# Turning five quantised inputs through two free PSUM banks, one round earlier

## The chip, the cores and the metric

The kernel runs on one core of a Trainium2 chip. The metric is the device time of one execution in microseconds (us), compared as the median of several executions. TensorE (PE in the profile) multiplies and transposes, VectorE (DVE) works elementwise and reduces, ScalarE (ACT) evaluates functions and copies, GpSimd (POOL) works elementwise and cannot reach PSUM, SyncE (SP) issues the transfers. The engines run their own instruction streams in program order and wait for each other on semaphores.

## The reference, cut to what matters

```
x = x + tanh(g_xattn[0]) * L0_xattn(layernorm(x), ctx, mask, mask)     # 16 heads of 8 channels
x = x + tanh(g_ffn[0])   * L0_ffn(layernorm(x))                        # quantised, 256 -> 1024 -> 256
x = x + tanh(g_xattn[1]) * L1_xattn(layernorm(x), ctx, ctx)
x = x + tanh(g_ffn[1])   * L1_ffn(layernorm(x))                        # 8 experts, best 2

def _act_quant(x):                              # inside L0_ffn, per token (row)
    scale = 127.0 / clip(max(abs(x)), 1e-5)
    return clip(round(x * scale), -128, 127) / scale
def _bitlinear(x, w, b):
    return einsum('bsd,hd->bsh', act_quant(x), weight_quant(w)) + b
h = gelu(bitlinear(x, w1, b1)); return bitlinear(h, w2, b2)
```

There are 8 batches of 128 tokens with 256 features. The change concerns the seam between the first attention and the first feed-forward layer: each batch's attention result is added to x, the row is normalised, scaled by 127 over its largest magnitude and rounded, and then has to be turned (transposed) so that TensorE can multiply it with the weights.

## The kernel before, in words

Everything is written out by hand: each engine's stream is a loop over rounds `i`, and inside a round over places (`u` from 0 to 7 on PE and ACT, `k` from 0 to 15 on DVE). Two tables keyed by (round, place) say where a batch's input is quantised on DVE (`QUANTISE_X`) and where it is turned on PE and evacuated by ACT (`TURN_X`). Nothing plans at run time; an instruction that is not ready holds up all that stands behind it on its engine.

The first attention is pipelined over rounds. DVE takes row maxima of scores (L806) from three PSUM banks, 0 to 2, in rounds 2 to 9. PE computes the scores again with the maximum taken off (L1184), ACT exponentiates them (L581), PE weighs the values (L1213), ACT copies the weighed values and sums out (`evac_oz`, L603), PE swaps the sums of heads into place through bank 7 (`swap_sums`, L1230), DVE takes reciprocals of the sums (`recip_sums`, L822), and POOL gates, scales and adds the result to x in five instructions (`attn_out`, L432 to L439). DVE then takes mean and variance (`stats_x0`, L785, L786) and POOL the reciprocal root (`rstd_of`, L394, L395).

Rounds 10 and 11 are the last of this loop (`LAST` is 11). They have no row maxima any more, so banks 0 to 2 are free in them. In these two rounds stand, on DVE, the clipping of the second weights (L839), the reciprocals of batches 5 and 6, the statistics of batches 4, 5 and 6 and the quantisations of batches 0 to 6. The reciprocals of batch 7 come last, and behind them the feed-forward layer begins with `hidden` (L930).

`quantise_x(b)` is five DVE instructions, each waiting for the one before: normalise (L789), largest magnitude (L853), two of one column (L843, L844), and round into one of two buffers `xr[b % 2]` (L858; the profile calls it rest). For b of 2 or more the last one waits until batch b-2 is turned. `turn_x(b)` is two transposes into bank 7 (L1242), `evac_x(b)` one ACT instruction that copies the bank to bf16 (L620). `up(b)` is the first product of the feed-forward layer; it uses banks 0 and 1 for even and 4 and 5 for odd batches, and stands on PE behind round 11.

Bank 7 is shared by `swap_sums`, the turned maxima, the projections of v and `turn_x`. So before the change a turn waits for the reciprocals (`z_recip`), for the evacuation of v (`v_evac`) and for the evacuation of the turn before it (`a_bf`).

Of the kernel before, what the change touches and what calls it, by code (L numbers as in the profile page):

```python
# [6 lines left out]
def gated_cross_attention_blocks(nc, x_in, ctx_in, mask_rows, mask_cols, g_xattn, g_ffn,  # L7
# [10 lines left out]
    ALU, ACT, AX = mybir.AluOpType, mybir.ActivationFunctionType, mybir.AxisListType  # L18

    NB, T, F = x_in.shape  # L20
    P = 128
# [9 lines left out]
    ROUND = 12582912.0  # L31
# [47 lines left out]
    with stack:  # L79
        def sb(name, shape, dt=f32):  # L80
            return stack.enter_context(nc.sbuf_tensor(name, shape, dt))

        def sem(name):
            return stack.enter_context(nc.semaphore(name))

        PS = stack.enter_context(nc.psum_tensor("PS", [P, 8, 512], f32))


        ident = sb("ident", [P, P])
# [74 lines left out]
        xr = rest[:, :].rearrange("p (a f) -> p a f", a=2)  # L164
        ozs = sb("ozs", [P, 2 * F])
        xq = sb("xq", [P, NB, FC, P], bf16)
# [51 lines left out]
        S = {n: sem(n) for n in names}  # L218
# [21 lines left out]
        LAST = NB + 3  # L240
# [7 lines left out]
        def pair_at(i, u, behind):  # L248
# [3 lines left out]

        QUANTISE_X = {(LAST - 1, 11): 0, (LAST - 1, 12): 1, (LAST, 3): 2, (LAST, 4): 3, (LAST, 5): 4,
                      (LAST, 10): 5, (LAST, 14): 6}
        TURN_X = {(LAST, 2): 0, (LAST, 3): 1, (LAST, 5): 2, (LAST, 6): 3, (LAST, 7): 4}

        def bcast(ap1d, n):
            return ap1d.partition_broadcast(n)  # L260
# [285 lines left out]
        def _(act):  # L546
# [27 lines left out]
            def exps(b, u):  # L574
                pairs = NP * b + u
                if pairs >= 4:
                    act.wait_ge(S["o_ps"], pairs // 2 * 2 - 2)
                for e in (1, 0):
                    n = 2 * pairs + 1 - e
                    act.wait_ge(S["t_ps"], n + 1)  # L580
                    act.activation(prob[:, u % 4, 2 * F * e:2 * F * (e + 1)], PS[:, RING + n % RING, :],  # L581
                                   ACT.Exp, scale=SCALE0).then_inc(S["prob_ready"], 1)
# [34 lines left out]
            def evac_x(b):  # L617

                act.wait_ge(S["a_ps"], b + 1)
                act.activation(xq[:, b, :, :].rearrange("p c t -> p (c t)"), PS[:, 7, 0:F], ACT.Copy, bias=-ROUND)\  # L620
                    .then_inc(S["a_bf"], 1)

            for i in range(LAST + 1):
                for u in range(NP):
                    at = pair_at(i, u, FIRST)
                    if at:
                        exps(*at)
                    if (i, u) in TURN_X:
                        evac_x(TURN_X[i, u])
                    if i < NB and u == 0:  # L630
                        evac_q(i)
                    if i < NB and u == k_place(i):
                        evac_k(i)
                    at = pair_at(i, u, FIRST + 2)
                    if at and at[1] == NP - 1:
                        evac_oz(at[0])
                    if i < NB and u == k_place(i) + 2:
                        middle_parts(i)
                    if i == NB and u == 1:
                        evac_weight_sums()  # L640
                    if 3 <= i < NB + 3 and u == MAXIMA_PLACE:
                        evac_maxima(i - 3)
                    if 3 <= i < NB + 3 and u == V_PLACE:
                        evac_v(i - 3)
                    if i == LAST - 1 and u in (0, 1):
                        narrow_weights(w1f, w1q, u, "w1_clip", "w1_done")
# [50 lines left out]
            for i in range(NB + 3):  # L697
                if 1 <= i <= NB:
                    gelu(i - 1)
                if i >= 3:  # L700
                    evac_h(i - 3)
                if i in (2, 3, 4):
                    evac_x(NB + i - 5)
                if i == NB + 1:
                    evac_t(0)
                    spread_k_a(0)
# [68 lines left out]
        def _(dve):  # L775
# [59 lines left out]
            def clip_weights(src, rounded, done):  # L835

                dve.wait_ge(S[rounded], 1)
                src = src[:, :, :].rearrange("p a b -> p (a b)")
                dve.tensor_scalar(src, src, ROUND + 1.0, ROUND - 1.0, ALU.min, ALU.max).then_inc(S[done], 1)  # L839
# [6 lines left out]
            def quantise_x(b):  # L846

                dve.wait_ge(S["rstd1"], b + 1)
                if b == 0:
                    dve.wait_ge(S["split_ready"], NB)  # L850
                    dve.wait_ge(S["q_ps"], NB)
                link(normalise(1, b, xn[:, b % 2, :]))
                link(dve.tensor_reduce(amax[:, b, 0:1], xn[:, b % 2, :], AX.X, ALU.max, apply_absolute_value=True))  # L853
                scales(amax[:, b, :]).then_inc(S["a_scales"], 1)
                dve.wait_ge(S["a_scales"], b + 1)
                if b >= 2:
                    dve.wait_ge(S["a_ps"], b - 1)
                dve.tensor_scalar(xr[:, b % 2, :], xn[:, b % 2, :], amax[:, b, 3:4], ROUND, ALU.mult, ALU.add)\  # L858
                    .then_inc(S["a_round"], 1)
# [17 lines left out]
            for i in range(NB + 5):  # L877
# [5 lines left out]
                for k in range(16):  # L883
# [10 lines left out]
                    if i == 10 and k == 8:  # L894
                        clip_weights(w2f, "w2_round", "w2_clip")
                    if (i, k) in QUANTISE_X:
                        quantise_x(QUANTISE_X[i, k])
                    if k == 2 and 6 <= i <= LAST:
# [203 lines left out]
        def _(pe):  # L1102
# [26 lines left out]
            def project_v(b):  # L1129
                pe.wait_ge(S["m_rows"], b + 1)  # L1130
                if b >= 3:
                    pe.wait_ge(S["z_recip"], b - 2)
                if b == 0:
                    pe.wait_ge(S["ld_v"], 32)
                for st in range(2):
                    mm = pe.matmul(PS[:, 7, st * P:(st + 1) * P], cs[:, b, st * P:(st + 1) * P], wv[:, :],
                                   start=True, stop=True)
                mm.then_inc(S["v_ps"], 1)
# [94 lines left out]

            def turn_x(b):
                pe.wait_ge(S["a_round"], b + 1)
                if b == 0:
                    pe.wait_ge(S["v_evac"], NB)
                pe.wait_ge(S["z_recip"], NB if b >= NB - 3 else NB - 1)
                if b:
                    pe.wait_ge(S["a_bf"], b)  # L1240
                for c in range(FC):
                    mm = pe.transpose(PS[:, 7, c * P:(c + 1) * P], xr[:, b % 2, c * P:(c + 1) * P], ident[:, :])  # L1242
                mm.then_inc(S["a_ps"], 1)

            for i in range(LAST + 1):
                for u in range(NP):
                    if u == 0 and i < NB:
                        project_q(i)
                    if u == k_place(i) and i < NB:
                        project_k(i)  # L1250
                    at = pair_at(i, u, FIRST)
                    for e in range(2):
                        scores((i - 2, 2 * u + e) if 2 <= i < NB + 2 else None, at, e)
                    at = pair_at(i, u, FIRST + 2)
                    if at:
                        weigh_values(*at)
                    if i == NB and u == 1:
                        sum_over_partitions()
                    if 3 <= i < NB + 3 and u == MAXIMA_PLACE:
                        turn_maxima(i - 3)  # L1260
                    if i >= 5 and u == (0 if i == LAST else Z_PLACE):
                        swap_sums(i - 5)
                    if 3 <= i < NB + 3 and u == V_PLACE:
                        project_v(i - 3)
                    if (i, u) in TURN_X:
                        turn_x(TURN_X[i, u])


            def up(b):
                pe.wait_ge(S["a_bf"], b + 1)  # L1270
                if b == 0:
                    pe.wait_ge(S["w1_done"], 2)
                    pe.wait_ge(S["s_max"], 16 * NB)
                if b == 1:
                    pe.wait_ge(S["prob_ready"], 2 * NP * NB)
                if b >= 2:
                    pe.wait_ge(S["h_lin"], b - 1)
                for hh in range(2):
                    for c in range(FC):
                        mm = pe.matmul(PS[:, 4 * (b % 2) + hh, :], xq[:, b, c, :], w1q[:, c, hh * 512:(hh + 1) * 512],  # L1280
                                       start=(c == 0), stop=(c == FC - 1))
                mm.then_inc(S["h_ps"], 1)
# [226 lines left out]
```

## Time and profile before

| | before |
|---|---|
| median of 3 runs | 358.35 us (356.70 to 358.82) |
| the profiled execution's own time | 359.93 us |
| its span, first to last instruction | 358.1 us |
| mean granted TensorE clock | 0.966 of full speed |
| busy: PE / DVE / ACT / POOL | 285.4 / 284.8 / 191.7 / 122.4 us |
| round 10 up to the last reciprocals but one | 143.0 to 153.6 us of the span |
| from there to the first `hidden` | 153.6 to 168.7 us |
| feed-forward layer on DVE | 168.7 to 201.0 us |

The span leaves out 1.8 us of the profiled execution's own time, which was itself 1.6 us above the median of the runs. Every start time below counts from the span's first instruction. PE and DVE are each busy for 80% of the span, so the mean does not tell which of them sets the end; a stage has to be read by itself.

### The profile page before, as it was taken

Reading aid. Unit: us, or ns where it says so; the run is one execution under the profiler, and the core shown is the slowest. Engines: PE = TensorE matmul, PEld = TensorE weight load, DVE = VectorE, ACT = ScalarE, POOL = GpSimd, SP = SyncE. Lnnn points to the kernel's source line nnn. Section 1 sums busy time; section 2 is a strip of 40 time slices with the busy share of each in tenths; the row PEclk is TensorE's granted clock in tenths of the full one; section 3 lists DMA queues with packets and bytes.
Section 4 is the critical chain, followed back from the end, with each engine's and each line's share of the span. In section 5 each row is a group of like instructions: output and inputs, shape, how many; then the busy total and the mean of one; then the engine's idle time right before and its main releaser. Section 6 shows DMA issues by size and latency. Waiting matters only on the chain.

```text
span 358.1 us, 6078 instructions
## 1 busy us (share of the span) xinstructions
PE 285.4 (80%) x2072; PEld 140.8 (39%) x2082; DVE 284.8 (80%) x559; ACT 191.7 (54%) x335; POOL 122.4 (34%) x196
## 2 busy tenths in 40 slices
PE   2449598779787788894795758798887899999994
PEld 1212233334243333331364534455556544444441
DVE  2478777978779989688999795989894687888885
ACT  3401168767788748875564465566665153333331
POOL 2580404174563717854578731222211000000000
PEclk9999999999999969999899998999999889999998
DMA  5696584737755000003300300000000000000000
GB/s 149 185 308 210 137 249 168 221 124 230 220 177 147 5 4 2 4 2 114 122 1 1 120 0 0 2 2 2 1 2 0 2 1 1 15 15 26 19 15 30
DMA packets 34950, 27.14 MB, mean 76 GB/s; under 512 B 3000, under 2 KB 34248, under 8 KB 34664
## 3 DMA queue, kind: packets, MB, share of 16 engines
q1 hardware_dynamic: 34920, 26.75, 24.4%
q8 instruction: 17, 0.28, 0.3%
q14 instruction: 13, 0.11, 0.1%
HBM read 19.27 MB, written 8.20 MB: 77 GB/s over the span
## 4 chain that ended last, share of the span: by engine, by line
PE 40%; DVE 25%; DMA 11%; issue 10%; ACT 7%; SPq 6%; POOL 1%; ACTq 0%; DVEq 0%; POOLq 0%
PE PS L1417 16%; DMA maxima<-mrows 4%; DMA qk_rows<-parts 4%; PE PS L1213 4%; PE PS L1184 4%; DVE m L806 3%; ACT wide L581 3%; DVE m L973 3%; DVE qst L974 3%; PE PS L1335 3%; SPq L267 3%; DVE amax L936 3%; PE PS L1460 2%; PE PS L1364 2%; DMA qst<-maxima 2%
## 5 line engine op out<-in xcount | busy, mean ns | idle before, releaser
L806 DVE TENSOR_REDUCE m<-PS 128x2 f32<-128x512 f32 x128 | 80.1, 681 | 17.6 <-PE PS L1152 17.0
L581 ACT ACTIVATE wide<-PS 128x512 f32<-128x512 f32 x128 | 68.5, 595 | 29.3 <-PE PS L1184 29.1
L1152 PE MATMUL PS<-kst,qst 64*128 64x256 bf16 x256 | 48.7, 313 | 8.0 <-DMA kst<-qk_rows 5.8
L1184 PE MATMUL PS<-qst,kst 64*128 64x256 bf16 x256 | 42.2, 284 | 15.3 <-DVE m L806 7.5
L1213 PE MATMUL PS<-wide,vz 128*32 128x256 f32 x512 | 42.7, 406 | 1.7 <-ACT ozs L603 1.4
L758 ACT ACTIVATE hr<-hr 128x512 f32<-128x512 f32 x32 | 20.2, 631 | 41.4 <-DVE hr L1037 41.3
L1417 PE MATMUL PS<-w1f,xt 128*128 128x512 f32 x64 | 34.6, 624 | 0.0
L1417 PE MATMUL PS<-w2f,xt 128*128 128x512 f32 x64 | 33.9, 612 | 0.0
L1184 PEld LDWEIGHTS PS<-qst,kst 64*128 64x128 bf16 x256 | 16.8, 96 | 42.4 <-ACT wide L581 19.2
L1037 DVE TENSOR_TENSOR hr<-PS,wide 128x512 f32<-128x512 f32 x32 | 22.1, 690 | 10.2 <-PE PS L1417 8.9
L1081 DVE SCALAR_TENSOR_TENSOR acc<-hr,gates,acc 128x256 f32<-128x256 f32 x56 | 26.9, 481 | 1.2
L712 ACT ACTIVATE qst<-qst 128x1024 f32<-128x1024 f32 x16 | 16.9, 1053 | 19.4 <-DVE qst L974 19.4
L973 DVE TENSOR_REDUCE m<-PS 128x8 f32<-128x1024 f32 x16 | 19.5, 1221 | 8.2 <-PE PS L1335 8.2
L1152 PEld LDWEIGHTS PS<-kst,qst 64*128 64x128 bf16 x256 | 17.3, 100 | 19.3 <-DVE m L806 10.0
L403 POOL TENSOR_TENSOR rest<-nat,parts 128x512 f32<-128x512 f32 x8 | 9.2, 1155 | 42.2 <-ACT parts L568 32.4
L394 POOL TENSOR_SCALAR var_eps<-mv 128x1 f32<-128x1 f32 x32 | 8.5, 265 | 40.6 <-DVE mv L786 40.2
L1364 PE MATMUL PS<-ident,qst 128*128 128x128 f32 x128 | 17.0, 276 | 5.8 <-ACT wide L719 5.4
L785 DVE BATCH_NORM_STATS2 stats<-xs 128x6 f32<-128x256 f32 x32 | 13.3, 416 | 9.1 <-DMA xs<-in_x 8.7
L974 DVE TENSOR_TENSOR qst<-PS,m 128x1024 f32<-128x1024 f32 x16 | 19.6, 1224 | 0.6
L719 ACT ACTIVATE wide<-PS 128x1024 f32<-128x1024 f32 x16 | 16.4, 1027 | 5.9 <-PE PS L1364 5.9
L1417 PEld LDWEIGHTS PS<-w2f,xt 128*128 128x128 f32 x64 | 12.7, 199 | 16.4 <-issue 16.4
L395 POOL TENSOR_TENSOR rstd<-var_eps,power 128x1 f32<-128x1 f32 x32 | 18.3, 571 | 2.7
(141 smaller groups left out, 529.9 us busy)
## 6 DMA issues: line engine op xcount, KB each, us to landing
qst<-qk_rows SPq DMA_DIRECT2D x7, 512.0 KB, 4.1
kst<-qk_rows SPq DMA_DIRECT2D x7, 512.0 KB, 5.8
qk_rows<-parts SPq DMA_DIRECT2D x8, 384.0 KB, 2.7
qk_rows<-parts SPq DMA_DIRECT2D x8, 256.0 KB, 3.1
qk_rows<-parts SPq DMA_DIRECT2D x8, 128.0 KB, 3.3
gate_mask<-in_mask_rows SPq DMA_DIRECT2D x1, 1024.0 KB, 7.7
w1f<-in_w_t SPq DMA_DIRECT2D x1, 1024.0 KB, 7.9
w2f<-in_w_t SPq DMA_DIRECT2D x1, 1024.0 KB, 8.1
```

The lines of the kernel that those rows point to most:

```text
L581: act.activation(prob[:, u % 4, 2 * F * e:2 * F * (e + 1)], PS[:, RING + n % RING, :], ACT.Exp, scale=SCALE0).then_inc(S["prob_ready"], 1)
L758: act.activation(he[:, n % 2, :], hb[:, n % 2, :], ACT.Gelu_apprx_tanh).then_inc(S["e_gelu"], 1)
L806: dve.tensor_reduce(m32[:, :, e, pr], PS[:, n % RING, :].rearrange("p (w s) -> p w s", w=2), AX.X, ALU.max, negate=True).then_inc(S["s_max ...
L973: link(dve.tensor_reduce(m1[:, b % 2, hf, :], s, AX.X, ALU.max))
L974: dve.tensor_tensor(dif[:, b % 2, hf * NH2:(hf + 1) * NH2, :], s, m1[:, b % 2, hf, :].unsqueeze(2).broadcast_to([P, NH2, P]), ALU.subtract)\
L1037: dve.tensor_tensor(hb[:, n % 2, :], PS[:, n % 4, :], eb[:, 512 * c:512 * (c + 1)], ALU.add)\
L1081: dve.scalar_tensor_tensor(out=acc[:, b % 2, :], in0=h, scalar=g, in1=acc[:, b % 2, :], op0=ALU.mult, op1=ALU.add).then_inc(S["e_acc"], 1)
L1152: mm = pe.matmul(PS[:, n % RING, tt * F:(tt + 1) * F], qst[head, z, pr, tt * P:(tt + 1) * P], kst[head, z, pr, :], start=True, stop=True)
L1184: mm = pe.matmul(PS[:, RING + n % RING, st * F:(st + 1) * F], kst[head, z, pr, st * P:(st + 1) * P], qst[head, z, pr, :], start=True, stop ...
L1213: mm = pe.matmul(PS[32 * j:32 * j + 32, 6, what * F:(what + 1) * F], w[:, c0:c0 + 32], p, start=(g == 0), stop=(g == 7), skip_group_check= ...
L1364: mm = pe.transpose(PS[:, 4 + h // 4, (h % 4) * P:(h % 4 + 1) * P], dif[:, b % 2, hf * NH2 + h, :], ident[:, :])
L1417: mm = pe.matmul(PS[:, q, :], xt[:, b, c, :], ew[c][:, 2 * q:2 * q + 2, :].rearrange("p e d -> p (e d)"), start=(c == 0), stop=(c == FC - 1))
```

## The change

The first two turns move from round 11 to round 10, and the turns of batches 0 to 4 leave bank 7 for banks 0 and 1 in alternation. The quantisations of batches 0 to 3 move forward with them. The turns in round 11 no longer wait for the reciprocals, and a turn waits for the evacuation of the batch before the last instead of the last. `up` of batch 0 now waits for five evacuations instead of one, since it writes banks 0 and 1.

```
-        QUANTISE_X = {(LAST - 1, 11): 0, (LAST - 1, 12): 1, (LAST, 3): 2, (LAST, 4): 3, (LAST, 5): 4,
+        QUANTISE_X = {(LAST - 1, 3): 0, (LAST - 1, 4): 1, (LAST - 1, 9): 2, (LAST - 1, 14): 3, (LAST, 3): 4,
                       (LAST, 10): 5, (LAST, 14): 6}
-        TURN_X = {(LAST, 2): 0, (LAST, 3): 1, (LAST, 5): 2, (LAST, 6): 3, (LAST, 7): 4}
+        TURN_X = {(LAST - 1, 5): 0, (LAST - 1, 7): 1, (LAST, 2): 2, (LAST, 3): 3, (LAST, 5): 4}
+        TURNED_EARLY = len(TURN_X)
+
+        def turn_bank(b):
+            return b % 2 if b < TURNED_EARLY else 7
...
-                act.activation(xq[:, b, :, :].rearrange("p c t -> p (c t)"), PS[:, 7, 0:F], ACT.Copy, bias=-ROUND)\
+                act.activation(xq[:, b, :, :].rearrange("p c t -> p (c t)"), PS[:, turn_bank(b), 0:F], ACT.Copy, bias=-ROUND)\
...
             def turn_x(b):
                 pe.wait_ge(S["a_round"], b + 1)
-                if b == 0:
+                if b < TURNED_EARLY:
+                    pe.wait_ge(S["s_max"], 16 * NB)
+                    if b >= 2:
+                        pe.wait_ge(S["a_bf"], b - 1)
+                else:
                     pe.wait_ge(S["v_evac"], NB)
-                pe.wait_ge(S["z_recip"], NB if b >= NB - 3 else NB - 1)
-                if b:
+                    pe.wait_ge(S["z_recip"], NB)
                     pe.wait_ge(S["a_bf"], b)
                 for c in range(FC):
-                    mm = pe.transpose(PS[:, 7, c * P:(c + 1) * P], xr[:, b % 2, c * P:(c + 1) * P], ident[:, :])
+                    mm = pe.transpose(PS[:, turn_bank(b), c * P:(c + 1) * P], xr[:, b % 2, c * P:(c + 1) * P], ident[:, :])
...
             def up(b):
-                pe.wait_ge(S["a_bf"], b + 1)
+                pe.wait_ge(S["a_bf"], max(b + 1, TURNED_EARLY))
```

How the change moves instructions on DVE in round 10. Lines of the changed kernel are 4 higher here: L793 to L862 is a quantisation, L843 with w2f the clipping, L826 the reciprocals, L789 and L790 statistics. Before, from the statistics of batch 4 on:

```order
L785 BN_STATS stats<-xs 128x6
L786 BN_AGGR mv<-stats 128x2
L839 TENSOR_SCALAR w2f<-w2f 128x2048
L789 TENSOR_SCALAR xn<-xs,mv,rstd 128x256
L853 TENSOR_REDUCE amax<-xn 128x1
L843 TENSOR_SCALAR amax<-amax 128x1
L844 RECIPROCAL amax<-amax 128x1
L858 TENSOR_SCALAR rest<-xn,amax 128x256
L822 RECIPROCAL recip_z<-PS 128x256
```

With the change, from the rounding of batch 1's input on:

```order
L862 TENSOR_SCALAR rest<-xn,amax 128x256
L843 TENSOR_SCALAR w2f<-w2f 128x2048
L793 TENSOR_SCALAR xn<-xs,mv,rstd 128x256
L857 TENSOR_REDUCE amax<-xn 128x1
L847 TENSOR_SCALAR amax<-amax 128x1
L848 RECIPROCAL amax<-amax 128x1
L862 TENSOR_SCALAR rest<-xn,amax 128x256
L826 RECIPROCAL recip_z<-PS 128x256
L793 TENSOR_SCALAR xn<-xs,mv,rstd 128x256
```

So the reciprocals of batch 5 had one quantisation ahead of them in round 10 and one between them and the reciprocals of batch 6; they now have three ahead (batches 0, 1, 2) and one behind (batch 3). In round 11, the quantisations between the reciprocals of batch 6 and the statistics of batch 6 are now those of batches 4 and 5; they were those of batches 2, 3, 4 and 5.

On PE, the end of round 10 and the start of round 11. L1230 is the swap of sums, L1242 a turn (L1234 and L1249 in the changed kernel). Before:

```order
L1230 MATMUL PS<-ozs,swap_z 128x256 x2
L1184 MATMUL PS<-qst,kst 128x256 x4
L1213 MATMUL PS<-wide,vz 32x256 x4
L1184 MATMUL PS<-qst,kst 128x256 x4
L1213 MATMUL PS<-wide,vz 32x256 x4
L1184 MATMUL PS<-qst,kst 128x256 x4
L1213 MATMUL PS<-wide,vz 32x256 x4
L1230 MATMUL PS<-ozs,swap_z 128x256 x2
```

With the change:

```order
L1234 MATMUL PS<-ozs,swap_z 128x256 x2
L1249 MATMUL PS<-ident,rest 128x128 x2
L1188 MATMUL PS<-qst,kst 128x256 x4
L1217 MATMUL PS<-wide,vz 32x256 x4
L1188 MATMUL PS<-qst,kst 128x256 x4
L1217 MATMUL PS<-wide,vz 32x256 x4
L1249 MATMUL PS<-ident,rest 128x128 x2
L1188 MATMUL PS<-qst,kst 128x256 x4
L1217 MATMUL PS<-wide,vz 32x256 x4
L1234 MATMUL PS<-ozs,swap_z 128x256 x2
```

Two turns stand between the two swaps of sums where none stood. On ACT the evacuation of batch 1's turn comes ahead of the copy of the attention's weighed values of batch 6 (`evac_oz`), which PE waits for before it weighs the values of batch 7.

## Rows read from the trace of the kernel before

**Rows 1.** First part of the page: engine, busy us (share of the span), instructions.
```profile
PE 285.4 (80%) x2072; PEld 140.8 (39%) x2082; DVE 284.8 (80%) x559; ACT 191.7 (54%) x335; POOL 122.4 (34%) x196
```
**Rows 2.** Busy time by stretch: length, busy of each engine (instructions), granted clock, DMA.
```profile
143.00:153.60 10.60, 9.67 (x96) 4.15 (x90) 6.65 (x15) 8.62 (x18) 7.38 (x11) 1.00 0.02 5
153.60:168.70 15.10, 10.92 (x97) 4.23 (x96) 13.33 (x32) 10.54 (x19) 7.71 (x13) 1.00 0.11 34
168.70:201.00 32.30, 22.74 (x148) 15.44 (x150) 31.37 (x62) 18.12 (x22) 23.85 (x40) 0.95 0.19 60
```
**Rows 3.** Waits of DVE from 143 to 203 us: total us, times, longest.
```profile
DVE recip_z L822 <- PE PS L1230: 3.6, 2, 2.4
DVE xn L789 <- POOL rstd L395: 1.0, 1, 1.0
```
**Rows 4.** Timeline of DVE: start us, us, instruction, [idle before it, who ended it].
```profile
143.62 1.20 DVE L839 TENSOR_SCALAR w2f<-w2f 128x2048 f32<-128x2048 f32 x1
144.73 0.41 DVE L789 TENSOR_SCALAR xn<-xs,mv,rstd 128x256 f32<-128x256 f32 x1
...
148.79 1.76 DVE L822 RECIPROCAL recip_z<-PS 128x256 f32<-128x256 f32 x1 [2.41 <-PE PS L1230]
150.47 0.32 DVE L789 TENSOR_SCALAR xn<-xs,mv,rstd 128x256 f32<-128x256 f32 x1
...
153.61 1.76 DVE L822 RECIPROCAL recip_z<-PS 128x256 f32<-128x256 f32 x1 [1.23 <-PE PS L1230]
155.28 0.37 DVE L785 BATCH_NORM_STATS2 stats<-xs 128x6 f32<-128x256 f32 x1
...
157.66 0.82 DVE L789 TENSOR_SCALAR xn<-xs,mv,rstd 128x256 f32<-128x256 f32 x1
...
160.02 0.89 DVE L789 TENSOR_SCALAR xn<-xs,mv,rstd 128x256 f32<-128x256 f32 x1
...
162.05 0.41 DVE L789 TENSOR_SCALAR xn<-xs,mv,rstd 128x256 f32<-128x256 f32 x1
...
163.60 0.42 DVE L785 BATCH_NORM_STATS2 stats<-xs 128x6 f32<-128x256 f32 x1
...
165.24 0.43 DVE L789 TENSOR_SCALAR xn<-xs,mv,rstd 128x256 f32<-128x256 f32 x1 [1.00 <-POOL rstd L395]
...
167.00 1.74 DVE L822 RECIPROCAL recip_z<-PS 128x256 f32<-128x256 f32 x1
168.67 2.37 DVE L930 SCALAR_TENSOR_TENSOR wide<-PS,inv,b 128x1024 f32<-128x1024 f32 x2
```
**Rows 5.** Timeline of POOL, same columns.
```profile
143.79 1.10 POOL L394 TENSOR_SCALAR var_eps<-mv 128x1 f32<-128x1 f32 x1 [0.68 <-DVE mv L786]
...
160.03 0.73 POOL L439 TENSOR_TENSOR xs<-xs,attn 128x256 f32<-128x256 f32 x1
164.34 0.23 POOL L394 TENSOR_SCALAR var_eps<-mv 128x1 f32<-128x1 f32 x1 [3.58 <-DVE mv L786]
```
**Rows 6.** Timeline of PE, same columns.
```profile
155.70 0.44 PE L1242 MATMUL PS<-ident,rest 128*128 128x128 f32 x2
156.07 0.40 PE L1184 MATMUL PS<-qst,kst 64*128 64x256 bf16 x4
...
162.19 0.44 PE L1242 MATMUL PS<-ident,rest 128*128 128x128 f32 x2 [0.68 <-DVE rest L858]
...
163.59 1.13 PE L1230 MATMUL PS<-ozs,swap_z 128*128 128x256 f32 x4
```
**Rows 7.** Timeline of ACT, same columns.
```profile
149.17 2.07 ACT L581 ACTIVATE wide<-PS 128x512 f32<-128x512 f32 x4 [1.02 <-PE PS L1184]
...
156.17 0.38 ACT L620 ACTIVATE xq<-PS 128x256 bf16<-128x256 f32 x1
```
**Rows 8.** Normalising and rounding on DVE in all: count, ns min/median/max.
```profile
L789 DVE TENSOR_SCALAR xn<-xs,mv,rstd x8: 318/421/889, 144.7 to 174.2; 128x256 f32<-128x256 f32 x8
L858 DVE TENSOR_SCALAR rest<-xn,amax x8: 354/443/736, 146.0 to 175.7; 128x256 f32<-128x256 f32 x8
```

## The prediction, made before the changed kernel ran

> **What bounds the kernel now.** The first part of the page shows PE and DVE both busy for 80% of the span [rows 1], which leaves open who sets the end, so I read by stretch. In the busy time by stretch, the reader is to look at the DVE column: 6.65 of 10.60 us in round 10, then 13.33 of 15.10 us up to the first `hidden`, then 31.37 of 32.30 us through the feed-forward layer [rows 2]. From 153.6 us on DVE is the engine that has no time left; before that it has 3.95 us free. The granted clock is 1.00 in both stretches that the change touches, so PE's durations there are at 2.4 GHz. The waits of DVE name the free time: 3.6 us behind the swap of sums, in two pieces, and 1.0 us behind POOL's reciprocal root [rows 3].
>
> The timeline of DVE puts it in order [rows 4]. Round 10: clipping at 143.62, quantisation 0 at 144.73, then 2.41 us idle until the reciprocals of batch 5 (148.79), quantisation 1 (150.47), and 1.23 us idle until the reciprocals of batch 6 (153.61). Round 11: statistics of batch 5 (155.28), quantisations 2 to 5 without a pause, and only at 163.60 the statistics of batch 6. Then 1.00 us idle for POOL, quantisation 6 (165.24), the reciprocals of batch 7 (167.00) and `hidden` (168.67).
>
> The important sight is between 155.28 and 163.60. The statistics of batch 6 need x of batch 6, and POOL had written it by 160.03 + 0.73 = 160.76 [rows 5]. DVE got to them 2.8 us later, because quantisations 2 to 5 stand ahead of them in its queue. All that follows hangs on these statistics: POOL's root, quantisation 6, the reciprocals of batch 7, `hidden`.
>
> **The change, part by part.**
>
> *Quantisations 2 and 3 leave round 11 on DVE.* One takes 163.60 - 162.05 = 1.55 us when POOL is still, and 162.05 - 160.02 = 2.03 or 160.02 - 157.66 = 2.36 us beside it [rows 4]. What is left between the statistics of batches 5 and 6 is about 0.5 + 2 x 2.0 = 4.5 us of DVE work, against 160.8 - 155.28 = 5.5 us that POOL needs for batch 6. So DVE will now wait for POOL there, and the statistics start with x of batch 6: 163.60 - 160.8 = **2.8 us** released. More is not to be had, since POOL's chain begins with the statistics of batch 5, behind the reciprocals of batch 6.
>
> *The reciprocals of batch 6 come later.* They start when the swap of sums is done, and I see two ways in which they slip.
> - By PE and ACT. Turn 0 now stands behind the swap of batch 5: 156.07 - 155.70 = 0.37 us of PE [rows 6], and PE is what ACT waits for there (1.02 us idle before the exponentials at 149.17 [rows 7]), so it counts fully. Evacuation 0 (0.38 us [rows 7]) fits into the wait that ACT has anyway. Evacuation 1 stands between ACT's last exponentials of batch 6 and the copy of its weighed values, and PE waits for that copy before it weighs batch 7 and swaps: 0.38 us. Turn 1 itself lies beside ACT's exponentials: nothing. Sum 0.75 us: the reciprocals of batch 6 go from 153.61 to 154.4.
> - By DVE. From 143.62 it does four quantisations (4 x 1.55), the clipping (144.73 - 143.62 = 1.11) and the reciprocals of batch 5 (150.47 - 148.79 = 1.68): 9.0 us, that is 152.6, in time. But POOL is busy for 7.38 of these 10.60 us [rows 2], and normalising and rounding take up to 0.89 and 0.74 us beside it, against 0.41 and 0.35 alone [rows 4, 8]: at worst 4 x 0.87 more, and one POOL instruction of 0.73 before the clipping, 4.2 us in all, that is 156.8. The medians, 0.42 and 0.44 [rows 8], give 0.1 each, and 153.0.
>
> The price therefore lies between 0.75 us and 156.8 - 153.6 = 3.2 us. I take **1.0 us**, near the low end, because three of the five steps meet POOL at most once, and add 0.25 to the PE path for quantisation 3, which runs beside POOL's last two steps of batch 5 and may end just behind the swap.
>
> *Two turns and evacuations leave round 11.* PE and ACT get 2 x 0.37 and 2 x 0.38 us back, and turn 4 no longer waits 0.68 us for quantisation 4 at the round's end [rows 6]. `up` of batch 0 and the swap of batch 7, now at 163.59, come out about where they were; DVE wants that swap at 167.0 - 1.8 = 165.2, so 0.5 us remains after its 1.13 us. Nothing gained, nothing lost.
>
> *The new waits.* `up` 0 waits for five evacuations; turn 4 already stood ahead of it on PE, so only ACT's last 0.38 us is new, and it lies beside the last weighing. The rounding of batch 2 waits for turn 0, which PE has done by about 149.1; DVE gets there at 143.62 + 2 x 1.55 + 1.11 + 1.2 = 149.0: nothing. Behind it in DVE's queue stand the reciprocals of batch 5, and for those POOL and the swap of batch 6 wait; DVE reaches them at 149.4 alone, 0.6 us after they could start. POOL's scaling and x of batch 5 slip with them, but are wanted only at 156. The clipping comes about 3 us later; its reader, ACT, converts the weights after the copy of batch 7, 15 us away. If that cover were gone it would cost these 3 us. No transfer is moved; the load of the expert weights, which waits for that conversion, has the rest of the layer to land.
>
> *Sum.* 2.8 - 1.0 = **1.8 us** off, for the profiled execution 359.93 - 1.8 = 358.1 us. That execution was slower than the median by 1.6 us; on the median of the runs it is 358.35 - 1.8 = **356.55 us**. What the layer behind does with it: DVE is busy for 97% of 168.7 to 201.0 [rows 2], so an earlier `hidden` moves everything behind it.
>
> **The rivals.**
>
> *1. DVE and POOL get in each other's way (slower).* The change puts DVE work into a stretch where POOL is busy for 70% of the time. The trace shows both directions: DVE's 0.41 becomes 0.89 us, and POOL's one-column step took 1.10 us at 143.79, beside the clipping, against 0.23 us at 164.34 [rows 5]. This decides from the point where the reciprocals of batch 6 start later than 153.61 + 2.8 = 156.4; from there on nothing of the gain is left. At the worst values above they start at 156.8: 0.4 us slower, 358.75 us. Halfway, at 155.6, 0.8 us is left, 357.55 us. Against the worst: it needs all nine steps to meet POOL at the worst moment, and the slowest whole quantisation above, 2.36 us, lost 0.81 us by it while others lost 0.5 or nothing.
> The Trainium skill, SBUF — State Buffer, section "Who interferes with whom", has this as an exclusive lock on a port pair shared by VectorE and GpSimd: whoever issues first holds it for the whole instruction and the other is blocked fully. By that rule, a VectorE step could lose a whole GpSimd step of 0.73 us instead of 0.4; as an estimate from the page, eight such steps and the clipping would cost up to 6.6 us, the reciprocals would start at 159.2, and the change would end 2.8 us slower. The trace agrees in kind (0.89 against 0.41 us), not in the size.
>
> *2. The gain is swallowed behind `hidden`.* Before `hidden` DVE's place is taken by another: ACT's table load, or the swap of batch 7. For it: the swap of batch 7 has only about 0.5 us to spare. Against it: DVE does not wait once between 165.24 and 201 [rows 3]. If the swap is 1.5 us late, 0.3 to 0.8 us of gain is left, 357.8 us.
>
> *3. Nothing slips in round 10.* The two copies fit into idle time, and all of 2.8 us is gained: 355.55 us. Against it: PE is busy for 9.67 of 10.60 us there [rows 2].
>
> *4. The change does not do what it says.* Quantisation 2 waits for turn 0, so if PE were late, it could not run ahead. By the times above it is not; 358.3 us.
>
> **How the numbers follow.** Forecast (gain 1.2 to 2.2 us) 0.58; rival 1 0.19, of it 0.04 below nothing; rival 2 0.11; rival 3 0.08; rival 4 0.04. The mechanism's ends are 355.55 and 358.75; the median of three runs is itself uncertain, with 2.1 us between the three shown, so I widen the low end by 0.6 us and the high end only to 358.8, since its outermost case is the rarest: 355.0 to 358.8. A measurement of this kernel tells about 1% from no change, 3.6 us. No mechanism found reaches that on either side, so within 1% gets 0.92; faster 0.05, for a clock granted better by chance; slower 0.03.
>
> **What would show it.** In the profile of the changed kernel: no DVE idle of over 0.5 us before the reciprocals of batch 5; these start at 149.4 to 151, those of batch 6 at 154.4 to 155.0, with the swap still the last releaser; the statistics of batch 6 start at once after POOL's addition, with 0.5 to 1.5 us of DVE idle before them put down to POOL; `hidden` starts at 166.9 instead of 168.67; DVE busy from there as before. It is wrong if the reciprocals of batch 6 follow directly on quantisation 3 at 156 or later (rival 1), if DVE idles before the reciprocals of batch 7 for the swap (rival 2), or if `hidden` is early and the end is not.

## The result, and the profile after

The changed kernel takes 355.40 us, the median of 20 runs (351.77 to 359.16), against 357.63 us for the kernel before (20 runs, 354.52 to 358.82). The ratio is 0.9927, with a 95% interval of 0.9901 to 0.9952: 2.6 us less (1.7 to 3.5), where 1.8 was forecast. The profiled execution took 357.71 us, 2.2 us less than that of before. The ratios leave out runs that lay over 1.5% above the fastest of their kernel, so they are not simply those of the medians; here that is 3 of the 20 after, but below it is 3 of 6 for pool_first and 10 of 14 for no_banks, whose ratios rest on few runs.

The page and the busy time by stretch, same columns as in [rows 1, 2]:

```profile
PE 284.3 (80%) x2082; PEld 141.0 (40%) x2082; DVE 284.6 (80%) x559; ACT 192.0 (54%) x335; POOL 122.3 (34%) x196
...
143.00:153.60 10.60, 9.63 (x86) 4.10 (x86) 9.25 (x25) 8.52 (x19) 6.89 (x10) 0.84 0.01 3
153.60:168.70 15.10, 11.54 (x106) 4.74 (x106) 11.69 (x24) 10.65 (x19) 8.88 (x16) 0.98 0.13 43
168.70:201.00 32.30, 24.48 (x152) 16.44 (x152) 30.75 (x62) 18.43 (x22) 23.58 (x41) 0.90 0.20 66
```

DVE's total is the same to 0.2 us: no work went away, it only moved. In round 10 DVE is now busy for 9.25 us of 10.60, not 6.65. But the granted clock of the first stretch is 0.84, not 1.00: in this execution TensorE ran for some microseconds of round 10 at its lower level, 1.2 GHz (0.50 granted from 145 to 147 us), and the swap of batch 5 came late by that, before anything that the change moves on PE. The second profile of the same kernel, taken later, has 1.00 there. DVE's timeline of the two, first profile:

```profile
150.19 0.35 DVE L862 TENSOR_SCALAR rest<-xn,amax 128x256 f32<-128x256 f32 x1 [0.80 <-PE PS L1249]
150.47 1.75 DVE L826 RECIPROCAL recip_z<-PS 128x256 f32<-128x256 f32 x1
...
155.27 1.76 DVE L826 RECIPROCAL recip_z<-PS 128x256 f32<-128x256 f32 x1 [1.23 <-PE PS L1234]
156.94 0.37 DVE L789 BATCH_NORM_STATS2 stats<-xs 128x6 f32<-128x256 f32 x1
...
162.46 0.43 DVE L789 BATCH_NORM_STATS2 stats<-xs 128x6 f32<-128x256 f32 x1 [0.70 <-POOL xs L443]
...
164.10 0.43 DVE L793 TENSOR_SCALAR xn<-xs,mv,rstd 128x256 f32<-128x256 f32 x1 [1.00 <-POOL rstd L399]
...
165.87 1.75 DVE L826 RECIPROCAL recip_z<-PS 128x256 f32<-128x256 f32 x1
167.53 2.37 DVE L934 SCALAR_TENSOR_TENSOR wide<-PS,inv,b 128x1024 f32<-128x1024 f32 x2
```

Second profile:

```profile
151.40 1.75 DVE L826 RECIPROCAL recip_z<-PS 128x256 f32<-128x256 f32 x1
...
155.52 1.76 DVE L826 RECIPROCAL recip_z<-PS 128x256 f32<-128x256 f32 x1 [0.54 <-PE PS L1234]
...
162.70 0.43 DVE L789 BATCH_NORM_STATS2 stats<-xs 128x6 f32<-128x256 f32 x1 [0.70 <-POOL xs L443]
164.34 0.43 DVE L793 TENSOR_SCALAR xn<-xs,mv,rstd 128x256 f32<-128x256 f32 x1 [1.00 <-POOL rstd L399]
166.11 1.75 DVE L826 RECIPROCAL recip_z<-PS 128x256 f32<-128x256 f32 x1
167.78 2.37 DVE L934 SCALAR_TENSOR_TENSOR wide<-PS,inv,b 128x1024 f32<-128x1024 f32 x2
```

The reader is to see the wait that is new, 0.70 us, and who ends it: the statistics of batch 6 now start with POOL's last addition, where before they started behind quantisation 5 without any wait [rows 4]. From the start of the reciprocals of batch 6 to `hidden` it is 12.26 us in both profiles of the change, and 168.67 - 153.61 = 15.06 us before: 2.80 us less.

The swaps of sums on PE, first profile of the change, then the second:

```profile
148.74 1.13 PE L1234 MATMUL PS<-ozs,swap_z 128*128 128x256 f32 x4
...
154.10 1.13 PE L1234 MATMUL PS<-ozs,swap_z 128*128 128x256 f32 x4
...
163.47 1.04 PE L1234 MATMUL PS<-ozs,swap_z 128*128 128x256 f32 x4
```

```profile
148.98 1.13 PE L1234 MATMUL PS<-ozs,swap_z 128*128 128x256 f32 x4
...
154.35 1.13 PE L1234 MATMUL PS<-ozs,swap_z 128*128 128x256 f32 x4
```

The first two of them before (the third, at 163.59, is in [rows 6]):

```profile
147.62 1.13 PE L1230 MATMUL PS<-ozs,swap_z 128*128 128x256 f32 x4
...
152.44 1.13 PE L1230 MATMUL PS<-ozs,swap_z 128*128 128x256 f32 x4
```

The swap of batch 5 is the last event ahead of the moved work, so I measure from it: **the stretch**, from the start of the swap of batch 5 on PE to the start of the first `hidden` on DVE, is 21.05 us before, and 18.79 and 18.80 us after. That is 2.26 us, made of 2.80 released and 0.54 lost between the two swaps (4.82 to 5.36 us). It repeats to 0.02 us, while whole runs of one kernel lie over 7 us apart, so the experiments are read by it.

### The profile page after: what moved, and what is told of

Same layout as the page of the kernel before. It is cut to its first block, busy times and chain, and to the rows that moved or that the text cites. A ratio compares the mean times of both kernels' runs of the same rounds, so it can differ in the third digit from the quotient of the medians.

```text
span 355.9 us, 6091 instructions
## 1 busy us (share of the span) xinstructions
PE 284.3 (80%) x2082; PEld 141.0 (40%) x2082; DVE 284.6 (80%) x559; ACT 192.0 (54%) x335; POOL 122.3 (34%) x196
## 4 chain that ended last, share of the span: by engine, by line
PE 41%; DVE 22%; issue 10%; DMA 9%; SPq 7%; ACT 7%; POOL 3%; ACTq 0%; DVEq 0%; POOLq 0%
PE PS L1424 16%; DVE m L810 4%; DMA maxima<-mrows 4%; PE PS L1217 4%; DMA qk_rows<-parts 4%; PE PS L1188 4%; DVE m L977 3%; ACT wide L585 3%; DVE qst L978 3%; SPq L271 2%; PE PS L1342 2%; PE PS L1467 2%; PE PS L1371 2%; DVE recip_z L826 2%; DMA qst<-maxima 2%
## 5 line engine op out<-in xcount | busy, mean ns | idle before, releaser
L789 DVE BATCH_NORM_STATS2 stats<-xs 128x6 f32<-128x256 f32 x32 | 13.3, 416 | 9.8 <-DMA xs<-in_x 8.7
L398 POOL TENSOR_SCALAR var_eps<-mv 128x1 f32<-128x1 f32 x32 | 7.7, 240 | 37.7 <-DVE mv L790 37.3
```

## The experiments

All stretches, in us, from one profile each; the ratio with its interval where a kernel was run several times. The five without a ratio were executed once each, at 354.63 to 357.95 us; by the scatter above, one execution says nothing of a difference of 1 or 2 us.

| kernel | swap 5 to swap 6 | swap 6 to `hidden` | stretch | ratio to before |
|---|---|---|---|---|
| before | 4.82 | 16.23 | 21.05 | |
| after, three profiles | 5.36 to 5.37 | 13.43 to 13.44 | 18.79 to 18.81 | 0.9927, 0.9871, 0.992 |
| banks_only | 4.82 | 16.23 | 21.05 | 0.9988 (0.9942 to 1.0034) |
| two_turns_only | 5.36 | 16.25 | 21.61 | 1.0044 (1.0002 to 1.0086) |
| copy_first | 5.04 | 13.43 | 18.47 | |
| dve_more_2 | 5.37 | 13.70 | 19.07 | |
| dve_more_6 | 5.37 | 14.85 | 20.22 | |
| pool_first | 5.37 | 12.48 | 17.85 | 0.9841 (0.9759 to 0.9923) |
| pool_first_before | 4.81 | 14.82 | 19.63 | |
| stats_early | 4.82 | 15.10 | 19.92 | |
| no_banks | 4.82 | 13.71 | 18.53 | 0.9886 (0.9833 to 0.9938) |
| three_orders | 5.04 | 12.13 | 17.17 | 0.986 (0.9802 to 0.9919) |

**The change once more (after_again).**

> The changed kernel once more, beside the variants that follow. Theory: the gain is made between the swap of batch 5 on PE and the first `hidden` on DVE. That stretch took 168.67 - 147.62 = 21.05 us before and 167.53 - 148.74 = 18.79 us in the first profile of the change; it should be 18.6 to 19.0 us again, whatever the granted clock did earlier, and the whole 2.0 to 3.0 us shorter than before. Rival: the stretch is long or short by the clock; then it differs by over 0.5 us from the first profile.

Stretch 18.80 us, against 18.79. Median of 6 runs 355.04 us against 358.82, ratio 0.9871 (0.9808 to 0.9935), 4.6 us by its middle and 2.3 us by its upper end. The theory holds for the stretch. The whole came out larger than forecast, in an interval too wide to say by how much.

**Banks alone (banks_only).** Both tables as before, `turn_bank` and the new waits kept.

```
-        QUANTISE_X = {(LAST - 1, 3): 0, (LAST - 1, 4): 1, (LAST - 1, 9): 2, (LAST - 1, 14): 3, (LAST, 3): 4,
+        QUANTISE_X = {(LAST - 1, 11): 0, (LAST - 1, 12): 1, (LAST, 3): 2, (LAST, 4): 3, (LAST, 5): 4,
-        TURN_X = {(LAST - 1, 5): 0, (LAST - 1, 7): 1, (LAST, 2): 2, (LAST, 3): 3, (LAST, 5): 4}
+        TURN_X = {(LAST, 2): 0, (LAST, 3): 1, (LAST, 5): 2, (LAST, 6): 3, (LAST, 7): 4}
```

> Banks 0 and 1 and the new waits, but both tables as before, so that no quantisation and no turn moves. Theory (the gain is the DVE queue ahead of the statistics of batch 6): nothing, ratio to before 1.000 within 0.003, stretch from the swap of batch 5 to `hidden` 21.0 us. Rival (the wait for the reciprocals and the shared bank held up the turns): part of the gain is here, 0.5 to 1.5 us.

Stretch 21.05 us, that of before. The wait of the turns for the reciprocals cost nothing: the banks only permit the move.

**The cost alone (two_turns_only).** The change with turns 0 and 1 early, but not quantisations 2 and 3; the new lines of its tables:

```
+        QUANTISE_X = {(LAST - 1, 3): 0, (LAST - 1, 4): 1, (LAST, 3): 2, (LAST, 4): 3, (LAST, 5): 4,
+        TURN_X = {(LAST - 1, 5): 0, (LAST - 1, 7): 1, (LAST, 5): 2, (LAST, 6): 3, (LAST, 7): 4}
```

> Turns 0 and 1 go to round 10 as in the change, with quantisations 0 and 1; quantisations 2 and 3 and turns 2 to 4 stay where they were in round 11. Theory: the cost without the gain. The two swaps of sums move apart from 4.82 to about 5.4 us, the statistics of batch 6 still wait behind quantisations 2 to 5, and the end is 0.5 us later than before, ratio 1.001 to 1.003. Rival (relief of PE and ACT in round 11 is what pays): faster than before by 0.5 us or more.

The swaps moved apart to 5.36 us, nothing came back, and the stretch is 0.56 us longer than before. Its ratio, 1.0044, is above 1 by its whole interval. So taking two turns off PE and ACT in round 11 pays nothing here; the 0.54 us of the change are these two turns and evacuations. The change itself, which also has quantisations 2 and 3 early (and turns 2 to 4 sooner behind them), is shorter than this kernel by 21.61 - 18.80 = 2.81 us: that is the gain by itself.

**Where in the 0.54 us (copy_first).** On ACT, `evac_oz` of batch 6 comes ahead of evacuation 1.

```
-                    if (i, u) in TURN_X:
+                    if (i, u) in TURN_X and (i, u) != (LAST - 1, 7):
                         evac_x(TURN_X[i, u])
...
                         evac_oz(at[0])
+                    if (i, u) == (LAST - 1, 7):
+                        evac_x(TURN_X[i, u])
```

> The change, with ACT copying the weighed values of batch 6 ahead of evacuation 1 instead of behind it. Theory (the 0.38 us of evacuation 1 stands on the way to the swap of batch 6): the two swaps lie 0.3 to 0.4 us closer, 5.0 instead of 5.36 us, and `hidden` follows, stretch from the swap of batch 5 to `hidden` 18.4 us. Rival (turn 1 on PE or turn 0 alone makes the slip): 5.36 and 18.8 us.

The two swaps in its profile:

```profile
147.80 1.13 PE L1236 MATMUL PS<-ozs,swap_z 128*128 128x256 f32 x4
...
152.84 1.13 PE L1236 MATMUL PS<-ozs,swap_z 128*128 128x256 f32 x4
```

5.04 us between the swaps: 0.33 of the 0.54 us were evacuation 1, which leaves 0.22 for turn 0. PE's timelines agree: the scores behind the swap of batch 5 started 1.07 us after it before (147.62 to 148.69) and 1.28 us after it in the change (148.74 to 150.02). The stretch shrank by the same 0.33.

**How near DVE is to the bound in round 10 (dve_more_2, dve_more_6).** Two or six reductions of unused results behind quantisation 3.

```
+                    if (i, k) == (LAST - 1, 15):
+                        for _ in range(2):      # 6 in the other
+                            link(dve.tensor_reduce(amax[:, NB - 1, 2:3], xn[:, 1, :], AX.X, ALU.max, apply_absolute_value=True))
```

> The change with two further reductions of 0.45 us each on DVE behind quantisation 3, results unused. Theory (DVE has 1.23 us idle ahead of the reciprocals of batch 6, or 0.54 us where the clock before was even): hidden by that idle time, or late by at most 0.4 us; stretch 18.8 to 19.2 us. Rival (DVE is already the bound of round 10, by its work or by POOL): 0.9 us later, 19.7 us.

> The same with six reductions, 2.7 us. Theory: the first 0.5 to 1.2 us are free, the rest delays the reciprocals of batch 6 and with them everything up to `hidden`, one for one: stretch 18.8 + 1.5 to 2.2, that is 20.3 to 21.0 us, at which nearly nothing of the gain is left. It shows the point from which contention would have eaten the gain. Rival (DVE has slack up to `hidden`): under 19.5 us.

Two cost 0.27 us, six cost 1.42, a stretch of 20.22 us, just under the 20.3 to 21.0 that were forecast. DVE's timeline of the one with six:

```profile
152.97 2.68 DVE L904 TENSOR_REDUCE amax<-xn 128x1 f32<-128x256 f32 x6
155.68 1.76 DVE L826 RECIPROCAL recip_z<-PS 128x256 f32<-128x256 f32 x1
```

The reciprocals follow the added work with no wait. Its clock was low in round 10 as in the first profile of the change, where DVE had waited 1.23 us there, so 2.68 - 1.23 = 1.45 us were to be lost, and 1.42 were. In the one with two the clock was even, as in the second profile, where DVE waited 0.54 us: 0.9 - 0.54 = 0.36, and 0.27 were lost. So, by these two points, each microsecond on DVE in round 10 beyond a reserve of 0.54 us (1.23 us where PE was late) costs about one at the end. As an estimate from that, the gain of 2.26 us would have been gone at 2.8 us of added work, or 3.5 us where PE was late.

**POOL's order, in both kernels (pool_first, pool_first_before).**

```
-                if i >= 6:
+                if i >= 6 and i != LAST:
                     rstd_of(1, i - 6, "mv1_ready", i - 5, "rstd1")
...
+                if i == LAST:
+                    pool.wait_ge(S["x0_ready"], i - 5)
                 if 5 <= i < NB + 5:
                     attn_out(i - 5)
+                if i == LAST:
+                    rstd_of(1, i - 6, "mv1_ready", i - 5, "rstd1")
```

> The change, and in POOL's last round but one the gating and adding of batch 6 comes ahead of the reciprocal root of batch 5 instead of behind it, so that three of its five steps are done before the reciprocals of batch 6 are. Theory (after the change POOL's chain sets the statistics of batch 6, which DVE waited 0.70 us for): x of batch 6 comes 1.6 us behind the end of the reciprocals of batch 6 instead of 5.5; the statistics start after quantisation 5; DVE then waits for the swap of batch 7 at about 164.5 and `hidden` comes 1.3 us earlier than in the change, stretch 17.5 us. Rival (PE's swap or DVE's own work is the bound already): under 0.3 us.

> The kernel before, with POOL's order of the run before last: gating and adding batch 6 ahead of the reciprocal root of batch 5. DVE's queue is untouched. Theory of the queue: the statistics of batch 6 stand behind quantisations 2 to 5 whatever POOL does, so only what those lose beside POOL can come back. Theory of contention: three of POOL's five steps leave the time of quantisations 2 to 4, which took 1.87, 2.36 and 2.03 us; each falls towards 1.55 us and the stretch of 21.05 us shrinks by 0.5 to 1.3 us. Without contention it stays within 0.1 us.

In the change it brought 0.95 us, not 1.3. DVE's waits and the last steps of its chain there:

```profile
157.24 0.41 DVE L797 TENSOR_SCALAR xn<-xs,mv,rstd 128x256 f32<-128x256 f32 x1 [0.46 <-POOL rstd L399]
160.44 0.43 DVE L797 TENSOR_SCALAR xn<-xs,mv,rstd 128x256 f32<-128x256 f32 x1 [1.00 <-POOL rstd L399]
162.42 1.75 DVE L830 RECIPROCAL recip_z<-PS 128x256 f32<-128x256 f32 x1
```

I had DVE going straight from quantisation 4 to 5; but POOL's root of batch 5, now behind the addition, came 0.46 us too late for it. The 0.70 us wait for POOL's addition is gone, and the reciprocals of batch 7 start behind quantisation 6, not behind the swap.

In the kernel before it brought 1.42 us, more than the 0.5 to 1.3 that were forecast, though it takes nothing out of DVE's queue and moves nothing in it. Normalising and rounding of quantisations 3 and 4 there, which had taken 0.82 to 0.89 and up to 0.74 us [rows 4, 8]:

```profile
156.16 0.41 DVE L793 TENSOR_SCALAR xn<-xs,mv,rstd 128x256 f32<-128x256 f32 x1
...
157.44 0.36 DVE L862 TENSOR_SCALAR rest<-xn,amax 128x256 f32<-128x256 f32 x1
157.71 0.41 DVE L793 TENSOR_SCALAR xn<-xs,mv,rstd 128x256 f32<-128x256 f32 x1
...
159.00 0.35 DVE L862 TENSOR_SCALAR rest<-xn,amax 128x256 f32<-128x256 f32 x1
```

DVE's order and its waits for the swap and for POOL's root (1.00 us) are as before; only instructions that run beside POOL, or had run beside it, differ. Quantisations 2, 3 and 4 took 1.87, 2.36 and 2.03 us and now take 1.75, 1.55 and 1.55. That is contention by itself, and its size: 1.42 us over three quantisations.

**The place of the statistics (stats_early, no_banks).** In the kernel before, the statistics of batch 6 go ahead of quantisation 5; `no_banks` adds POOL's order from above.

```
+                    if k == 9 and i == LAST:
+                        stats_x0(NB - 2)
                     if (i, k) in QUANTISE_X:
                         quantise_x(QUANTISE_X[i, k])
...
-                    if k == 12 and i == LAST:
-                        stats_x0(NB - 2)
```

> The kernel before, with the statistics of batch 6 ahead of quantisation 5 instead of behind it; banks, turns and all quantisations stay. Theory (only the place of these statistics in DVE's queue matters): they start at 162 instead of 163.6, quantisation 5 fills the 1.00 us in which DVE waited for POOL's root, and the stretch falls from 21.05 to 20.0 us. Rival (DVE's whole work is the bound): 21.0 us.

> The kernel before with two changes of order alone, no new bank and no turn moved: POOL adds batch 6 ahead of the root of batch 5, and DVE takes the statistics of batch 6 ahead of quantisation 5. Theory: 1.42 us from the contention and 1.0 us from the wait that is filled, stretch 18.6 us, ratio to before 0.993, as much as the change itself. Rival (the new banks are needed for such a gain): stretch over 20 us.

DVE's timeline of stats_early:

```profile
160.73 0.42 DVE L785 BATCH_NORM_STATS2 stats<-xs 128x6 f32<-128x256 f32 x1
...
161.29 0.38 DVE L789 TENSOR_SCALAR xn<-xs,mv,rstd 128x256 f32<-128x256 f32 x1
...
162.81 0.41 DVE L789 TENSOR_SCALAR xn<-xs,mv,rstd 128x256 f32<-128x256 f32 x1
...
166.23 2.37 DVE L930 SCALAR_TENSOR_TENSOR wide<-PS,inv,b 128x1024 f32<-128x1024 f32 x2
```

Quantisation 5 (161.29) now lies where DVE had waited for POOL's root, and quantisation 6 (162.81) follows it with no wait. The two ends of the stretch in no_banks:

```profile
149.85 1.13 PE L1234 MATMUL PS<-ozs,swap_z 128*128 128x256 f32 x4
```

```profile
168.38 2.37 DVE L934 SCALAR_TENSOR_TENSOR wide<-PS,inv,b 128x1024 f32<-128x1024 f32 x2
```

19.92 us, where 20.0 was forecast, and 18.53, where 18.6 was. With two steps in another order and neither a new bank nor a moved turn, the kernel before comes 0.27 us below the change in the stretch, and the ratio (0.9886) cannot tell it from the change.

**Three orders on top of the change (three_orders, beside after_beside).** The edits of copy_first, pool_first and stats_early together.

> The change with three changes of order: the copy of batch 6 ahead of evacuation 1 on ACT, POOL's addition of batch 6 ahead of the root of batch 5, and the statistics of batch 6 ahead of quantisation 5. Theory: 0.33 us from the first, 0.95 us from the second, and from the third only 0.3 us, because then the swap of batch 7 on PE ends last, 9.3 us behind the start of the reciprocals of batch 6; stretch 17.2 us, ratio to before 0.988 to 0.990, faster than the change by 1.6 us. Rival (DVE stays the bound): the third gives its full 1.0 us, stretch 16.5 us.

> The changed kernel beside the last two, on the same chip. Theory: stretch 18.8 us, ratio to before 0.990 to 0.995, that is slower than the kernel with three changes of order by 1.6 us and equal to the one without new banks within 0.5 us.

17.17 us, and 18.81 for the change beside it. DVE's timeline:

```profile
163.12 1.76 DVE L832 RECIPROCAL recip_z<-PS 128x256 f32<-128x256 f32 x1 [1.62 <-PE PS L1240]
164.80 2.38 DVE L940 SCALAR_TENSOR_TENSOR wide<-PS,inv,b 128x1024 f32<-128x1024 f32 x2
```

DVE now waits 1.62 us for the swap of batch 7: PE's and ACT's round 11 is the bound, so a further change of order on DVE alone should bring nothing; no run tried one. The medians are 351.72 us (6 runs) and 355.66 us (12 runs), the ratios 0.986 (0.9802 to 0.9919) and 0.992 (0.9864 to 0.9976). The intervals overlap; that it is the fastest rests on the stretch, 1.64 us shorter.

## Why the prediction was right or wrong, point by point

- **What bounds.** DVE's queue ahead of the statistics of batch 6: right. Shown by stats_early (the queue alone, 1.13 us), by banks_only (nothing without the move) and by two_turns_only (2.81 us between it and the change).
- **2.8 us released.** Measured 2.80 us, with the wait for POOL's addition where it was said to be, 0.70 us of the 0.5 to 1.5 named.
- **1.0 us for the later reciprocals of batch 6: over-priced.** It measured 0.54. Two parts failed. The sum for PE and ACT was 0.75: turn 0 was counted fully at 0.37 and cost 0.22, evacuation 1 at 0.38 and cost 0.33. And the 0.25 added for quantisation 3 was nothing: DVE still waited 0.54 us or more for the swap. So the sum should have been 2.8 - 0.54 = 2.26 us, and the forecast of 1.8 was low by the 0.46. The forecast median of 356.55 us also stood on 358.35 us for the kernel before, which over 20 runs came to 357.63; that the median of the change was 1.15 us below the forecast is for 0.7 us this base, and nothing that the prediction foresaw.
- **"DVE gets there at 149.0", the rounding of batch 2 against turn 0.** With an even clock nothing, as said (no such wait in the second profile). In the first profile DVE waited 0.80 us for turn 0, since PE was late. That is a wait which the signs named in advance did not allow for. The reciprocals of batch 5, behind it, could have started 1.17 us behind their swap, as before, at 149.91, and started at 150.47; the swaps lie 5.36 us apart as in the second profile (5.37), so these 0.56 us cost nothing further.
- **Starts named in advance.** Reciprocals of batch 5 at 150.47 (149.4 to 151 named); those of batch 6 at 155.27 (154.4 to 155.0 named) and `hidden` at 167.53 (166.9 named): both late by what the clock took from PE ahead of the swap of batch 5, which started 1.12 us later than before. Against that swap they are early.
- **"About 0.5 us to spare" for the swap of batch 7: mis-sized.** In three_orders the reciprocals start 163.12 - 162.04 = 1.08 us behind that swap's start. In the change it started at 163.47, so it was ready at 164.55, and the reciprocals came at 165.87: 1.3 us to spare. The prediction let this swap stay "about where they were"; from the swap of batch 6 to it took 11.15 us before and 9.37 in the change, 1.78 us less, where its two turns (2 x 0.37) and the wait of 0.68 us give 1.42. "Nothing gained" was right only in that nobody waited for it.
- **What the layer behind does.** From `hidden` to the first row maxima of the second attention it is 35.53 us before and in seven other profiles, among them the second and third of the change. It is 35.76 to 36.06 us in six, the first of the change among them; five of these have a granted clock of 0.83 from 10 to 20 us behind `hidden`, where the eight have 1.00. The gain passes through, but for up to 0.5 us with the clock.
- **Rival 1, contention.** The mechanism is real, and pool_first_before shows it at 1.42 us in the kernel before. It did not decide. In round 10 DVE has the wait for the swap as a reserve, of which the prediction's median case had left more (153.0 against 154.4) than the 0.54 us measured; and in round 11 the contention that is left now ends in the wait for POOL's addition. The Trainium skill, SBUF — State Buffer, section "Who interferes with whom", says that where the two engines use the port pair that they share, the one that comes second is blocked for the other's whole instruction. A pair of rows of the change agrees in kind, not in full. POOL's step of 0.73 us took 1.44 from 146.97 on, when the clipping had run since 146.60 and went on to 147.82. DVE's next normalising began at 147.73, beside that step, which ended at 148.41, and took 0.82 us instead of 0.41. As an estimate by that page's rule, a full block would make them 0.85 + 0.73 = 1.58 and 0.68 + 0.41 = 1.09 us:

```profile
146.60 1.22 DVE L843 TENSOR_SCALAR w2f<-w2f 128x2048 f32<-128x2048 f32 x1
147.73 0.82 DVE L793 TENSOR_SCALAR xn<-xs,mv,rstd 128x256 f32<-128x256 f32 x1
```

```profile
146.97 1.44 POOL L419 TENSOR_TENSOR vsb<-vsb,bv 128x256 f32<-128x256 f32 x1 [2.33 <-ACT vsb L599]
```

- **Rivals 2, 3 and 4.** Not borne out: the gain was not swallowed, the slip was not nothing, and quantisation 2 did run ahead.

What stays open: the stretch accounts for 2.26 us of a measured difference of 2.6 us (1.7 to 3.5); the two later comparisons have their middles at 4.6 and 2.9 us. All but one of the three intervals hold 2.26, and that one ends at 2.3. Whether some tenths more come from elsewhere, the runs do not settle.

## What to carry to other kernels

An instruction at the end of a chain that starts on another engine should stand in its queue where that chain lets it start, and not behind work that nobody waits for yet; here the place of one pair of statistics was worth 1.13 us, and with POOL's order beside it 2.52 us, as much as two freed PSUM banks and five moved turns (2.26 us). A move is priced by the two events between which it lies: read the time from the last event ahead of it to the first behind it, in before and after, and it repeats to hundredths where whole runs scatter by microseconds. When two engines slow each other, moving the work of the one that is not waited for can be worth as much as a move on the one that is: 1.42 us for POOL's order here, 1.13 for the place of the statistics on DVE.

## What the runs showed of the hardware

The largest surprise is that stretches which the experiments leave alone come in two lengths, that the longer one goes with a lower granted clock of TensorE each time, and that this falls in other places from profile to profile. From the last split of the maxima on DVE to the swap of batch 5, the program of all kernels here is the same up to DVE's quantisations, which PE does not wait for. It took 6.27 to 6.31 us in nine of the fourteen profiles and 7.54 to 7.58 in five: the first of the change, pool_first, three_orders, dve_more_6, and stats_early, which is the kernel before up to there. From 135 to 150 us the granted clock is 0.89 in each of the five and 1.00 in each of the nine. The four projections of v there, for instance, took 1.22 us in the first profile of the change and 0.71 in the second. The end has two lengths as well: from the routing's logits on DVE to the last instruction it is 72.6 to 72.7 us or 73.8 to 74.1 us, the longer one with a granted clock of 0.66 to 0.83 from 280 to 290 us in each case, the shorter one always with 1.00. So one profile can show a change 1.3 us better or worse by nothing that it did.
